# Head-attention products of the second layer: from shared between GpSimd and VectorE to one VectorE instruction per kind and tile

## The chip, the cores and the metric

One core of one Trainium2 chip runs the program. The metric is the device time of one execution in microseconds (us), as the median of the timed runs. TensorE (PE in the profile) multiplies matrices and transposes, VectorE (DVE) does elementwise work and reductions, ScalarE (ACT) does activations and copies, GpSimd (POOL) does elementwise work, and SyncE (SP) issues most DMAs. Each engine has its own instruction stream, and they meet through semaphores.

## The reference

The input is 1024 rows (32 sequences of 32) of 144 features. Two conditioned transformer blocks run one after the other, each with 16 heads of 9 features and an MLP of 576. The first block attends causally along the sequence. The second attends over the heads of each single row, which makes its attention elementwise across rows:

```python
q, k, v = (qkv[:, :, 0], qkv[:, :, 1], qkv[:, :, 2])       # each n t h d, h = 16, d = 9
attn = jnp.einsum('nthd,ntkd->nthk', q * scale, k)          # 16 x 16 for each row
attn = jax.nn.softmax(attn, axis=-1)
out = jnp.einsum('nthk,ntkd->nthd', attn, v)
```

For a row, `attn` needs 16*16*9 = 2304 products and `out` needs 16*9*16 = 2304 products. Everything around it is per row as well: `x + gate * f(norm(x) * (1 + scale) + shift)`, four times (two norms in each block), where `norm` divides by `sqrt(v + EPS)`.

## The kernel before

The rows are cut into 8 tiles of 128, one row per partition. All five engines run a software pipeline written out by hand (`pipeline`, L212): in turn i an engine calls its own `turn(i, have)`, whose steps each work on a tile i - lag, with a lag of 0 to 6. There are 14 turns; 13 are written out and turn 7 is the one pass of a loop. The order inside `turn` is the order on the engine: nothing is moved by a planner. VectorE's `turn` begins at L705, GpSimd's at L328, TensorE's at L1029 and ScalarE's at L459.

Head attention of one tile goes like this. ScalarE copies queries, keys and values from PSUM to `QKV` (L447). The score products `pq` (2304 a partition) are cut into four pieces of four heads, 576 elements each. GpSimd makes pieces 0, 1 and 2 and VectorE piece 3, both with the line at L192 in `head_scores`. VectorE sums each piece over the 9 features (`sum_scores`, L660), takes the maximum over heads and subtracts it. ScalarE takes the exponential into `P1` (L451). The value products `pa` (again 2304) are cut in the same way: pieces 0 to 2 on GpSimd, piece 3 on VectorE, both at L200 in `head_values`, and VectorE sums them over 16 heads (`sum_values`, L686). `heads_context` (L691) multiplies by the inverse sum, and two VectorE transposes (L697, L702) bring the result into the form that TensorE multiplies (`project1`, L1025).

The operands of the two products differ in form. For `pq` the innermost dimension, the 9 features, is contiguous in q, in k and in the output. For `pa` the innermost dimension is the 16 heads: contiguous in P1 and in the output, but 9 floats (36 bytes) apart in v.

GpSimd also computes the inverse root for all four norms (`inverse_root`, L309): `ve` = variance + eps (L312), then `rstd` = ve to the power -0.5 (L314), both 128x1. VectorE's `modulate` (L599) waits for `rstd` and writes `xm`, from which TensorE's transposes and matmuls follow.

The order on VectorE in one turn, cut to what matters: statistics of norms 3 and 0; `centre` 3 and 0; `gate`(0), `residual`(0); `modulate`(3); statistics of norm 1; sum of value piece 0; `variance`(1); value piece 3 and sum of piece 1; `centre`(1); `modulate`(0) and (1); sums of value pieces 3 and 2; score piece 3; `causal_max`; a sum; `causal_shift`; a sum between each of `heads_context`, `heads_to_rows`, `silu_hidden` (L640, L643) and `features_to_rows`; `heads_max`; `gate`(3); `gate`(1), which waits for TensorE's `mlp_out` (L1003) of the tile that `silu_hidden` has just finished; `residual`(1); statistics of norm 2; `gate`(2), which waits for `project1`; `modulate`(2).

TensorE is strictly in order too. Between `modulate`(1) and `silu_hidden` it runs the transposes of `xm`, `hidden`(0), `queries_keys` and `mlp_out`(1); then `transpose_probs` (L950) waits for `silu_hidden` of the tile before, `mlp_out`(0) follows, then `weigh_values` and `project1`, for which `gate`(2) waits.

Of the kernel before, what the change touches and what calls it, by code (L numbers as in the profile page):

```python
# [6 lines left out]
ALU = mybir.AluOpType  # L7
ACT = mybir.ActivationFunctionType
AX = mybir.AxisListType


NSEQ, SEQ, D = 32, 32, 144
H = 16
HD = D // H
P = 128
# [4 lines left out]
HG = 4  # L20
# [9 lines left out]
LO, HI = 0, 64  # L30
SCALE_A = 1
MAX_LAG = 6
POOL_PIECES = 3
WARMUP = 14
LOOP_FROM = 7

# [21 lines left out]
def build(nc, x, cond, w, heads, ones_of_scales, out):  # L58
    ctx = ExitStack()
    with ctx:  # L60
# [12 lines left out]
        QKV = sb("QKV", [P, TILES, 3 * D])  # L73
        P1 = sb("P1", [P, TILES, H * H])
# [55 lines left out]
        pq = sb("pq", [P, H, H, HD])  # L130
        s1 = sb("s1", [P, H, H])
# [4 lines left out]
        pa = sb("pa", [P, H, HD, H])  # L136
        o1 = sb("o1", [P, H, HD])
# [17 lines left out]
        for n in (  # L155

                "cleared built ones act_c dve_c1 dve_c2 dve_c pe_cT act_cT pe_mod0 pe_mod1 pe_mod2 pe_mod3 "
                "act_mod0 act_mod1 act_mod2 act_mod3 split0 split1 rest_ones rest middle warm borders zeros_qkv zeros_behind zeros_up padded w2half "
                "zeroed held "

# [4 lines left out]
                "pe_v act_v pe_qk act_q act_k pe_s dve_mx dve_s act_p "  # L165
                "pe_pT act_pT pe_av dve_rs dve_ctx pe_cxT act_cxT pe_pr0 dve_g0 dve_x0 "
                "pe_up0 act_th dve_h pe_dn0 dve_g1 dve_x1 "
                "pe_qkv act_qkv dve_mx1 dve_e1 act_p1 dve_sum1 dve_ri1 dve_ctx1 dve_y1 dve_y2 pe_pr1 dve_g2 dve_x2 "
                "pe_up1 act_h1 pe_dn1 dve_g3 dve_x3 out "

                "pool_pq dve_pq dve_s1 pool_pa dve_pa dve_o1").split():
            S[n] = sem(n)

        def tile(ap, t):

            return ap[:, bass.ds(t, 1), :].rearrange("p a f -> p (a f)")
# [6 lines left out]

        def chunks(ap, p):
            return ap.rearrange("(k p) n -> p k n", p=p)

        def head_scores(engine, t, piece):

            hs = slice(piece * HG, (piece + 1) * HG)
            q = tile(QKV, t)[:, 0:D].rearrange("p (h d) -> p h d", d=HD)[:, hs, :]  # L190
            k = tile(QKV, t)[:, D:2 * D].rearrange("p (h d) -> p h d", d=HD)
            return engine.tensor_tensor(pq[:, hs], q.unsqueeze(2).broadcast_to([P, HG, H, HD]),  # L192
                                        k.unsqueeze(1).broadcast_to([P, HG, H, HD]), ALU.mult)

        def head_values(engine, t, piece):

            hs = slice(piece * HG, (piece + 1) * HG)
            p = tile(P1, t).rearrange("p (h k) -> p h k", k=H)[:, hs, :]
            v = tile(QKV, t)[:, 2 * D:3 * D].rearrange("p (h d) -> p d h", d=HD)
            return engine.tensor_tensor(pa[:, hs], p.unsqueeze(2).broadcast_to([P, HG, HD, H]),  # L200
                                        v.unsqueeze(1).broadcast_to([P, HG, HD, H]), ALU.mult)

        def first(t):

            return isinstance(t, int) and t == 0
# [65 lines left out]
        def _(pool):  # L271
# [41 lines left out]
                pool.wait_ge(S[f"pool_ve{i}"], t + 1)  # L313
                nc.gpsimd.tensor_tensor(rstd[i][:], ve[i][:], mhalf[:], ALU.pow).then_inc(S[f"rstd{i}"], 1)  # L314

            def score_products(t, piece):
                if not first(t):
                    pool.wait_ge(S["dve_s1"], t * HG)
                pool.wait_ge(S["act_qkv"], t + 1)
                head_scores(nc.gpsimd, t, piece).then_inc(S["pool_pq"], 1)  # L320

            def value_products(t, piece):
                if not first(t):
                    pool.wait_ge(S["dve_o1"], t * HG)
                pool.wait_ge(S["act_p1"], t + 1)
                head_values(nc.gpsimd, t, piece).then_inc(S["pool_pa"], 1)

            def turn(i, have):  # L328

                if have(5):  # L330
                    t = i - 5
                    value_products(t, 1)
                if have(1):
                    t = i - 1
                    inverse_root(t, 0)
                if isinstance(i, int) and i == 0:
                    rest_of_setup()
                if have(3):
                    t = i - 3
                    inverse_root(t, 1)  # L340
                if have(5):
                    t = i - 5
                    value_products(t, 2)
                if have(4):
                    t = i - 4
                    score_products(t, 0)
                    score_products(t, 1)
                    score_products(t, 2)
                if have(3):
                    t = i - 3  # L350
                    inverse_root(t, 2)
                if have(4):
                    t = i - 4
                    value_products(t, 0)
                if have(5):
                    t = i - 5
                    inverse_root(t, 3)
# [161 lines left out]
        def _(dve):  # L519
# [123 lines left out]
                nc.vector.scalar_tensor_tensor(hT[0][0:ML, MC - 1, :], th[0:ML, MC - 1, :], 1.0, bank_c[0:ML, 0:P],  # L643
                                               ALU.add, ALU.mult).then_inc(S["dve_h"], 1)

            def score_products(t, piece):
                dve.wait_ge(S["act_qkv"], t + 1)
                head_scores(nc.vector, t, piece).then_inc(S["dve_pq"], 1)

            def value_products(t, piece):  # L650
                dve.wait_ge(S["act_p1"], t + 1)
                head_values(nc.vector, t, piece).then_inc(S["dve_pa"], 1)

            def sum_scores(t, piece):
                hs = slice(piece * HG, (piece + 1) * HG)
                if piece < POOL_PIECES:
                    dve.wait_ge(S["pool_pq"], t * POOL_PIECES + piece + 1)
                else:
                    dve.wait_ge(S["dve_pq"], t + 1)
                nc.vector.tensor_reduce(s1[:, hs], pq[:, hs], axis=AX.X, op=ALU.add).then_inc(S["dve_s1"], 1)  # L660

            def heads_max(t):
                dve.wait_ge(S["dve_s1"], t * HG + HG)
                nc.vector.tensor_reduce(mx1[:], s1[:], axis=AX.X, op=ALU.max).then_inc(S["dve_mx1"], 1)

            def heads_shift(t):
# [10 lines left out]
                dve.wait_ge(S["dve_sum1"], t + 1)  # L677
                nc.vector.reciprocal(ri1[:], rs1[:]).then_inc(S["dve_ri1"], 1)

            def sum_values(t, piece):  # L680
                hs = slice(piece * HG, (piece + 1) * HG)
                if piece < POOL_PIECES:
                    dve.wait_ge(S["pool_pa"], t * POOL_PIECES + piece + 1)
                else:
                    dve.wait_ge(S["dve_pa"], t + 1)
                nc.vector.tensor_reduce(o1[:, hs], pa[:, hs], axis=AX.X, op=ALU.add).then_inc(S["dve_o1"], 1)  # L686

            def heads_context(t):
                dve.wait_ge(S["dve_ri1"], t + 1)
                dve.wait_ge(S["dve_o1"], t * HG + HG)  # L690
                nc.vector.tensor_tensor(ctx1[:, :, 0:H].rearrange("p d h -> p h d"), o1[:],  # L691
                                        ri1[:].unsqueeze(2).broadcast_to([P, H, HD]), ALU.mult).then_inc(S["dve_ctx1"], 1)

# [11 lines left out]
            def turn(i, have):  # L705
# [32 lines left out]
                if have(4):  # L738
                    t = i - 4
                    heads_sum_inverse(t)  # L740
                    sum_values(t, 0)
                if have(2):
                    t = i - 2
                    variance(t, 1)
                if have(4):
                    t = i - 4
                    value_products(t, 3)
                    sum_values(t, 1)
                if have(2):
                    t = i - 2  # L750
                    centre(t, 1)
# [9 lines left out]
                    modulate(t, 1)  # L761
                if have(4):
                    t = i - 4
                    sum_values(t, 3)
                    sum_values(t, 2)
                if have(3):
                    t = i - 3
                    score_products(t, 3)
                if have(1):
                    t = i - 1  # L770
                    causal_max(t)
                if have(3):
                    t = i - 3
                    sum_scores(t, 3)
                if have(1):
                    t = i - 1
                    causal_shift(t)
                if have(4):
                    t = i - 4
                    heads_context(t)  # L780
                if have(3):
                    t = i - 3
                    sum_scores(t, 0)
                if have(4):
                    t = i - 4
                    heads_to_rows(t)
                if have(3):
                    t = i - 3
                    sum_scores(t, 1)
                if have(2):  # L790
                    t = i - 2
                    silu_hidden(t)
                if have(3):
                    t = i - 3
                    sum_scores(t, 2)
                if have(4):
                    t = i - 4
                    features_to_rows(t)
# [329 lines left out]
```

## Time and profile before

| | |
|---|---|
| time, median of 3 runs | 267.78 us (267.6 to 268.72) |
| span of the profiled execution | 265.8 us |
| what lies around the span (median less span) | 1.98 us |
| DVE busy | 200.4 us (75%), 415 instructions |
| PE busy | 188.2 us (71%) |
| POOL busy | 115.4 us (43%), 145 instructions |
| ACT busy | 101.3 us (38%) |

The profiled execution's own time is not listed apart from the runs; its span is 265.8 us, first to last instruction. Busy time of an instruction in the trace runs from where the engine takes it up to its end, so it includes the time in which it is held by another engine's use of the same memory path. Consecutive instructions of an engine overlap by some hundredths of a microsecond in the trace, so the distance from start to start is a little shorter than the duration.

### The profile page before, as it was taken

Reading aid. Unit: us, or ns where it says so; the run is one execution under the profiler, and the core shown is the slowest. Engines: PE = TensorE matmul, PEld = TensorE weight load, DVE = VectorE, ACT = ScalarE, POOL = GpSimd, SP = SyncE. Lnnn points to the kernel's source line nnn. Section 1 sums busy time; section 2 is a strip of 40 time slices with the busy share of each in tenths; the row PEclk is TensorE's granted clock in tenths of the full one; section 3 lists DMA queues with packets and bytes.
Section 4 is the critical chain, followed back from the end, with each engine's and each line's share of the span. In section 5 each row is a group of like instructions: output and inputs, shape, how many; then the busy total and the mean of one; then the engine's idle time right before and its main releaser. Section 6 shows DMA issues by size and latency. Waiting matters only on the chain.

```text
span 265.8 us, 5557 instructions
## 1 busy us (share of the span) xinstructions
PE 188.2 (71%) x2208; PEld 141.2 (53%) x2208; DVE 200.4 (75%) x415; ACT 101.3 (38%) x228; POOL 115.4 (43%) x145
## 2 busy tenths in 40 slices
PE   7519825789997398798698878877586766634764
PEld 2203604567674296577377657745564652524553
DVE  8247204253889998999999999999979988969510
ACT  2202412627564136257328544743621420602101
POOL 8601001111628904860782378077436908826010
PEclk9955665879999779799979988999979977955957
DMA  5230202120000000000000000000000000000000
GB/s 129 53 94 23 69 30 61 34 72 29 2 0 2 2 0 2 4 0 2 11 2 0 14 2 0 5 11 2 0 14 0 0 2 12 0 12 2 11 0 11
DMA packets 5673, 4.80 MB, mean 18 GB/s; under 512 B 530, under 2 KB 5066, under 8 KB 5648
## 3 DMA queue, kind: packets, MB, share of 16 engines
q1 hardware_dynamic: 5374, 3.95, 5.3%
q10 hardware_dynamic: 274, 0.51, 0.8%
q8 instruction: 17, 0.28, 0.4%
q14 instruction: 8, 0.07, 0.1%
HBM read 3.87 MB, written 0.59 MB: 17 GB/s over the span
## 4 chain that ended last, share of the span: by engine, by line
DVE 40%; PE 28%; SPq 12%; issue 12%; ACT 3%; DMA 3%; POOL 2%; POOLq 0%; DVEq 0%; ACTq 0%
DVE xm L599 10%; DVE o L686 7%; SPq L230 5%; PE bank_g L1025 4%; PE bank_e L1003 4%; DVE pq L192 4%; PE bank_a L922 4%; SPq L228 3%; DVE s L660 3%; PE bank_b L990 3%; PE bank_f L990 3%; DMA w<-in_L_cond_b 3%; DVE st L580 2%; PE bank_b L950 2%; DVE u L592 2%
## 5 line engine op out<-in xcount | busy, mean ns | idle before, releaser
L312 POOL TENSOR_TENSOR ve<-mv,epst 128x1 f32<-128x1 f32 x32 | 12.2, 383 | 130.0 <-DVE mv L585 130.0
L200 POOL TENSOR_TENSOR pa<-P,QKV 128x576 f32<-128x576 f32 x24 | 41.1, 1717 | 4.4 <-ACT P L451 4.4
L599 DVE SCALAR_TENSOR_TENSOR xm<-u,rstd,MOD 128x144 f32<-128x144 f32 x32 | 38.8, 1221 | 3.4 <-POOL rstd L314 3.1
L192 POOL TENSOR_TENSOR pq<-QKV 128x576 f32<-128x576 f32 x24 | 34.7, 1469 | 0.6 <-ACT QKV L447 0.6
L990 PE MATMUL bank_f<-xmT,w 128*128 128x128 f32 x128 | 24.1, 366 | 1.9 <-ACT xmT L394 1.9
L990 PEld LDWEIGHTS bank_f<-xmT,w 128*128 128x128 f32 x128 | 23.0, 275 | 3.3 <-ACT xmT L394 3.3
L660 DVE TENSOR_REDUCE s<-pq 128x64 f32<-128x576 f32 x32 | 23.1, 728 | 0.1
L388 ACT ACTIVATE MOD<-bank_e 128x432 f32<-128x432 f32 x32 | 16.9, 528 | 16.3 <-PE bank_e L883 16.3
L686 DVE TENSOR_REDUCE o<-pa 128x36 f32<-128x576 f32 x32 | 22.5, 726 | 0.0
L883 PE MATMUL bank_e<-stack,tileb 96*128 96x432 bf16 x32 | 13.1, 408 | 10.5 <-DVE stack L562 7.8
L990 PE MATMUL bank_b<-xmT,w 128*128 128x128 f32 x128 | 18.9, 309 | 1.3 <-ACT xmT L394 1.2
L314 POOL TENSOR_TENSOR rstd<-ve,mhalf 128x1 f32<-128x1 f32 x32 | 18.5, 578 | 2.5
L922 PE MATMUL bank_a<-xmT,wqk 128*100 128x128 f32 x128 | 19.4, 315 | 0.1
L990 PEld LDWEIGHTS bank_b<-xmT,w 128*128 128x128 f32 x128 | 17.5, 219 | 3.6 <-ACT xmT L394 3.3
L922 PEld LDWEIGHTS bank_a<-xmT,wqk 128*100 128x100 f32 x128 | 17.5, 197 | 2.1 <-issue 1.3
L1025 PE MATMUL bank_g<-wp,y 32*32 32x144 f32 (+1 forms) x320 | 13.6, 319 | 4.5 <-DVE g L609 4.5
L609 DVE TENSOR_TENSOR g<-bank_g,MOD 128x144 f32<-128x144 f32 x16 | 4.8, 298 | 14.4 <-PE bank_g L1003 10.3
L1011 PE MATMUL bank_e<-wqkv,xmT 128*128 128x432 f32 x32 | 15.0, 596 | 0.5 <-ACT xmT L394 0.5
L394 ACT ACTIVATE xmT<-bank_f 128x256 f32<-128x256 f32 x8 | 3.1, 383 | 30.2 <-PE bank_f L894 30.2
L1003 PE MATMUL bank_e<-w,hT 128*128 128x144 f32 (+1 forms) x80 | 13.0, 317 | 2.1 <-DVE hT L643 2.1
L613 DVE TENSOR_TENSOR X<-X,g 128x144 f32<-128x144 f32 x32 | 13.8, 431 | 0.7
L192 DVE TENSOR_TENSOR pq<-QKV 128x576 f32<-128x576 f32 x8 | 14.3, 1783 | 0.0
(137 smaller groups left out, 375.5 us busy)
## 6 DMA issues: line engine op xcount, KB each, us to landing
out<-X SPq DMA_DIRECT2D x8, 72.0 KB, 1.6
X<-in_x SPq DMA_DIRECT2D x1, 504.0 KB, 5.6
wa<-in_L_cond_Wa SPq DMA_DIRECT2D x1, 486.0 KB
wa<-in_L_cond_ada_w ACTq DMA_DIRECT2D x1, 486.0 KB
w<-in_L_cond_W SPq DMA_DIRECT2D x1, 288.0 KB
w<-in_L_cond_fc_w SPq DMA_DIRECT2D x1, 288.0 KB
w<-in_L_cond_W SPq DMA_DIRECT2D x1, 285.8 KB
w<-in_L_cond_fc_w SPq DMA_DIRECT2D x1, 285.8 KB
```

The lines of the kernel that those rows point to most:

```text
L192: return engine.tensor_tensor(pq[:, hs], q.unsqueeze(2).broadcast_to([P, HG, H, HD]), k.unsqueeze(1).broadcast_to([P, HG, H, HD]), ALU.mult)
L200: return engine.tensor_tensor(pa[:, hs], p.unsqueeze(2).broadcast_to([P, HG, HD, H]), v.unsqueeze(1).broadcast_to([P, HG, HD, H]), ALU.mult)
L314: nc.gpsimd.tensor_tensor(rstd[i][:], ve[i][:], mhalf[:], ALU.pow).then_inc(S[f"rstd{i}"], 1)
L388: nc.scalar.activation(MOD[:, bass.ds(t, 1), 3 * q:3 * q + 3, :].rearrange("p a k f -> p (a k f)"), bank_e[:, 0:3 * D], ACT.Copy).then_inc ...
L599: nc.vector.scalar_tensor_tensor(xm[i][:, 1:1 + D], u[i][:], rstd[i][:], mod(t, 3 * i), ALU.mult, ALU.add).then_inc(S[f"xm{i}"], 1)
L660: nc.vector.tensor_reduce(s1[:, hs], pq[:, hs], axis=AX.X, op=ALU.add).then_inc(S["dve_s1"], 1)
L686: nc.vector.tensor_reduce(o1[:, hs], pa[:, hs], axis=AX.X, op=ALU.add).then_inc(S["dve_o1"], 1)
L922: last = mm(bank_a[0:HI + GW, col:col + P], wqk[:, k, which, j, :], xmT[0][:, k, :], start=k == 0, stop=k == KC - 1)
L990: last = mm(dst, w1[i][:, k, m * P:m * P + cols], xmT[xi][:, k, :], start=k == 0, stop=k == KC - 1)
L1003: last = mm(dst, hT[i][0:r, m, :], w2[i][0:r, m, :], start=m == 0, stop=m == MC - 1)
L1011: last = mm(bank_e[:, 0:3 * D], xmT[2][:, k, :], wqkv[:, k, :], start=k == 0, stop=k == KC - 1)
L1025: last = mm(bank_g[32 * s:32 * s + 32, 0:D], y2[32 * s:32 * s + rows, j, 0:SEQ], wp1[32 * s:32 * s + rows, j, :], start=j == 0, stop=j == 4)
```

## The change

GpSimd loses all six product instructions of each tile and keeps `inverse_root`. VectorE makes all 2304 score products in one instruction where piece 3 stood, and all 2304 value products in one where value piece 3 stood. The four sums of each kind become one instruction over all 16 heads: that of the values after `modulate`(1), that of the scores between `causal_max` and `causal_shift`. The sums that stood between the later steps are gone, and the helpers `head_scores` and `head_values` with them.

```diff
-POOL_PIECES = 3
...
-                "pool_pq dve_pq dve_s1 pool_pa dve_pa dve_o1").split():
+                "dve_pq dve_s1 dve_pa dve_o1").split():
...
-            def score_products(t, piece):
+            def score_products(t):
                 dve.wait_ge(S["act_qkv"], t + 1)
-                head_scores(nc.vector, t, piece).then_inc(S["dve_pq"], 1)
+                q = tile(QKV, t)[:, 0:D].rearrange("p (h d) -> p h d", d=HD)
+                k = tile(QKV, t)[:, D:2 * D].rearrange("p (h d) -> p h d", d=HD)
+                nc.vector.tensor_tensor(pq[:], q.unsqueeze(2).broadcast_to([P, H, H, HD]),
+                                        k.unsqueeze(1).broadcast_to([P, H, H, HD]), ALU.mult).then_inc(S["dve_pq"], 1)
+            def value_products(t):
                 dve.wait_ge(S["act_p1"], t + 1)
+                p = tile(P1, t).rearrange("p (h k) -> p h k", k=H)
+                v = tile(QKV, t)[:, 2 * D:3 * D].rearrange("p (h d) -> p d h", d=HD)
+                nc.vector.tensor_tensor(pa[:], p.unsqueeze(2).broadcast_to([P, H, HD, H]),
+                                        v.unsqueeze(1).broadcast_to([P, H, HD, H]), ALU.mult).then_inc(S["dve_pa"], 1)
+            def sum_scores(t):
+                dve.wait_ge(S["dve_pq"], t + 1)
+                nc.vector.tensor_reduce(s1[:], pq[:], axis=AX.X, op=ALU.add).then_inc(S["dve_s1"], 1)
...
+            def sum_values(t):
+                dve.wait_ge(S["dve_pa"], t + 1)
+                nc.vector.tensor_reduce(o1[:], pa[:], axis=AX.X, op=ALU.add).then_inc(S["dve_o1"], 1)
```

## Rows read from the trace of the kernel before

**Rows 1.** Busy time, share of the span and instructions of each engine.
```profile
PE 188.2 (71%) x2208; PEld 141.2 (53%) x2208; DVE 200.4 (75%) x415; ACT 101.3 (38%) x228; POOL 115.4 (43%) x145
```
**Rows 2.** Chain of waits that ended last, share of the span by engine.
```profile
DVE 40%; PE 28%; SPq 12%; issue 12%; ACT 3%; DMA 3%; POOL 2%; POOLq 0%; DVEq 0%; ACTq 0%
```
**Rows 3.** DVE groups by line and shape: busy us, mean ns, idle before.
```profile
L599 DVE SCALAR_TENSOR_TENSOR xm<-u,rstd,MOD 128x144 f32<-128x144 f32 x32 | 38.8, 1221 | 3.4 <-POOL rstd L314 3.1
L660 DVE TENSOR_REDUCE s<-pq 128x64 f32<-128x576 f32 x32 | 23.1, 728 | 0.1
L686 DVE TENSOR_REDUCE o<-pa 128x36 f32<-128x576 f32 x32 | 22.5, 726 | 0.0
L192 DVE TENSOR_TENSOR pq<-QKV 128x576 f32<-128x576 f32 x8 | 14.3, 1783 | 0.0
L613 DVE TENSOR_TENSOR X<-X,g 128x144 f32<-128x144 f32 x32 | 13.8, 431 | 0.7
L200 DVE TENSOR_TENSOR pa<-P,QKV 128x576 f32<-128x576 f32 x8 | 10.8, 1353 | 0.0
```
**Rows 4.** Timeline of DVE in the steady turns: start us, duration us, operation.
```profile
130.47 1.67 DVE L613 TENSOR_TENSOR X<-X,g 128x144 f32<-128x144 f32 x1
...
133.41 1.17 DVE L200 TENSOR_TENSOR pa<-P,QKV 128x576 f32<-128x576 f32 x1
...
135.44 3.13 DVE L599 SCALAR_TENSOR_TENSOR xm<-u,rstd,MOD 128x144 f32<-128x144 f32 x2
...
139.82 1.86 DVE L192 TENSOR_TENSOR pq<-QKV 128x576 f32<-128x576 f32 x1
...
143.46 0.40 DVE L691 TENSOR_TENSOR ctx<-o,ri 128x144 f32<-128x144 f32 x1
...
145.37 0.68 DVE L640 SCALAR_TENSOR_TENSOR hT<-th,bank_b 128x512 f32<-128x512 f32 x1
...
148.21 0.31 DVE L609 TENSOR_TENSOR g<-bank_e,MOD 128x144 f32<-128x144 f32 x1 [0.38 <-PE bank_e L1003]
...
150.36 0.31 DVE L609 TENSOR_TENSOR g<-bank_g,MOD 128x144 f32<-128x144 f32 x1
150.58 1.74 DVE L599 SCALAR_TENSOR_TENSOR xm<-u,rstd,MOD 128x144 f32<-128x144 f32 x1
...
155.95 0.36 DVE L599 SCALAR_TENSOR_TENSOR xm<-u,rstd,MOD 128x144 f32<-128x144 f32 x1
```
**Rows 5.** Timeline of POOL beside it.
```profile
133.56 1.08 POOL L312 TENSOR_TENSOR ve<-mv,epst 128x1 f32<-128x1 f32 x1 [0.74 <-DVE mv L585]
134.72 0.55 POOL L314 TENSOR_TENSOR rstd<-ve,mhalf 128x1 f32<-128x1 f32 x1
...
137.01 4.05 POOL L192 TENSOR_TENSOR pq<-QKV 128x576 f32<-128x576 f32 x3
```
**Rows 6.** Timeline of POOL and of DVE in turn 10, where they meet.
```profile
223.24 3.35 POOL L200 TENSOR_TENSOR pa<-P,QKV 128x576 f32<-128x576 f32 x2
...
225.76 1.90 DVE L200 TENSOR_TENSOR pa<-P,QKV 128x576 f32<-128x576 f32 x1
```
**Rows 7.** Timeline of PE, the same four transposes in turns 6 and 8.
```profile
146.29 0.66 PE L950 MATMUL bank_b<-ident,p 128*128 128x128 f32 x4 [0.97 <-DVE hT L643]
...
192.33 1.12 PE L950 MATMUL bank_b<-ident,p 128*128 128x128 f32 x4 [2.69 <-DVE hT L643]
```
**Rows 8.** Timeline of DVE in turn 8, and one line of turn 11.
```profile
191.42 0.67 DVE L640 SCALAR_TENSOR_TENSOR hT<-th,bank_b 128x512 f32<-128x512 f32 x1
...
197.79 0.30 DVE L609 TENSOR_TENSOR g<-bank_g,MOD 128x144 f32<-128x144 f32 x1
...
250.05 0.31 DVE L609 TENSOR_TENSOR g<-bank_g,MOD 128x144 f32<-128x144 f32 x1 [1.75 <-PE bank_g L1003]
```
**Rows 9.** Windows: length; PE, PEld, DVE, ACT, POOL busy; granted clock; DMA.
```profile
146.00:148.00 2.00, 1.71 (x14) 1.67 (x14) 1.83 (x6) 1.02 (x3) 0.00 (x0) 1.00 0.00 0
...
192.00:194.00 2.00, 1.67 (x8) 1.67 (x9) 1.88 (x6) 0.51 (x1) 0.00 (x0) 0.52 0.00 0
```

More of the change, by code:

```diff
@@ L185, in chunks @@
             return ap.rearrange("(k p) n -> p k n", p=p)
[L187 to L201, printed above, removed]
         def first(t):
@@ L314, in inverse_root @@
                 nc.gpsimd.tensor_tensor(rstd[i][:], ve[i][:], mhalf[:], ALU.pow).then_inc(S[f"rstd{i}"], 1)
-            def score_products(t, piece):
[L317 to L326, printed above, removed]
             def turn(i, have):
-                if have(5):
-                    t = i - 5
-                    value_products(t, 1)
                 if have(1):
@@ L340, in turn @@
                     inverse_root(t, 1)
[L341 to L348, printed above, removed]
                 if have(3):
@@ L351, in turn @@
                     inverse_root(t, 2)
-                if have(4):
-                    t = i - 4
-                    value_products(t, 0)
                 if have(5):
@@ L644, in silu_hidden @@
                                                ALU.add, ALU.mult).then_inc(S["dve_h"], 1)
-            def score_products(t, piece):
+            def score_products(t):
                 dve.wait_ge(S["act_qkv"], t + 1)
-                head_scores(nc.vector, t, piece).then_inc(S["dve_pq"], 1)
-            def value_products(t, piece):
-                dve.wait_ge(S["act_p1"], t + 1)
[L652 to L660, printed above, removed]
+                q = tile(QKV, t)[:, 0:D].rearrange("p (h d) -> p h d", d=HD)
[3 more added lines that the diff above has]
+            def value_products(t):
+                dve.wait_ge(S["act_p1"], t + 1)
+                p = tile(P1, t).rearrange("p (h k) -> p h k", k=H)
[5 more added lines that the diff above has]
+                nc.vector.tensor_reduce(s1[:], pq[:], axis=AX.X, op=ALU.add).then_inc(S["dve_s1"], 1)
             def heads_max(t):
-                dve.wait_ge(S["dve_s1"], t * HG + HG)
+                dve.wait_ge(S["dve_s1"], t + 1)
                 nc.vector.tensor_reduce(mx1[:], s1[:], axis=AX.X, op=ALU.max).then_inc(S["dve_mx1"], 1)
@@ L678, in heads_sum_inverse @@
                 nc.vector.reciprocal(ri1[:], rs1[:]).then_inc(S["dve_ri1"], 1)
[L680 to L686, printed above, removed]
+            def sum_values(t):
+                dve.wait_ge(S["dve_pa"], t + 1)
+                nc.vector.tensor_reduce(o1[:], pa[:], axis=AX.X, op=ALU.add).then_inc(S["dve_o1"], 1)
             def heads_context(t):
                 dve.wait_ge(S["dve_ri1"], t + 1)
-                dve.wait_ge(S["dve_o1"], t * HG + HG)
+                dve.wait_ge(S["dve_o1"], t + 1)
                 nc.vector.tensor_tensor(ctx1[:, :, 0:H].rearrange("p d h -> p h d"), o1[:],
@@ L740, in turn @@
                     heads_sum_inverse(t)
-                    sum_values(t, 0)
                 if have(2):
@@ L746, in turn @@
                     t = i - 4
-                    value_products(t, 3)
-                    sum_values(t, 1)
+                    value_products(t)
                 if have(2):
@@ L763, in turn @@
                     t = i - 4
-                    sum_values(t, 3)
-                    sum_values(t, 2)
+                    sum_values(t)
                 if have(3):
                     t = i - 3
-                    score_products(t, 3)
+                    score_products(t)
                 if have(1):
@@ L773, in turn @@
                     t = i - 3
-                    sum_scores(t, 3)
+                    sum_scores(t)
                 if have(1):
@@ L780, in turn @@
                     heads_context(t)
-                if have(3):
-                    t = i - 3
-                    sum_scores(t, 0)
                 if have(4):
@@ L786, in turn @@
                     heads_to_rows(t)
-                if have(3):
-                    t = i - 3
-                    sum_scores(t, 1)
                 if have(2):
@@ L792, in turn @@
                     silu_hidden(t)
-                if have(3):
-                    t = i - 3
-                    sum_scores(t, 2)
                 if have(4):
```

## The prediction, made before the changed kernel ran

> **What bounds the kernel now.** I read the busy shares first: the reader is to see that no engine is full, that VectorE is the busiest with 200.4 us and that GpSimd is busy for 43% of the span [rows 1]. Then the chain of waits: VectorE holds 40% of it and TensorE 28%, so neither alone sets the end [rows 2]. Then the groups of VectorE by shape: the same 128x144 operation that ends at about 0.36 us elsewhere has a mean of 1.221 us at L599 [rows 3]. The timelines of VectorE and GpSimd, laid side by side, say why: at 150.58, at 130.47 and twice at 135.44 a VectorE instruction with two SBUF operands ends together with a 576-element piece of GpSimd's [rows 4, 5]. VectorE is held while GpSimd works. Last I read TensorE around `silu_hidden`, and the granted clock there [rows 7, 9]. In the middle of the kernel a turn is 23.9 us (the value product of 133.41 has fellows at 109.50 and 157.30), and VectorE stands idle in it only 0.38 us, before `gate`(1) [rows 4]. So here VectorE's order is the bound, and what it loses to GpSimd is in the bound.
>
> **What goes.** Free durations: `xm` 0.37 us (the free one at 155.95 has 0.36) and `X` 0.31 us, like the multiplications `g` of the same shape [rows 4]. L599 sums to 38.8 us, and 32 at 0.37 would be 11.8: 27.0 us are held time. L613 has 13.8, and 32 at 0.31 are 9.9: 3.9 us [rows 3]. In a steady turn that is 1.74-0.36, 1.67-0.31 and 3.13-0.65, together 5.2 us [rows 4]. For the smaller groups `u` and `ctx`, which have such operands too, I put 1.4 us, an estimate. In all 32.3 us of VectorE's time. The GpSimd work itself goes as well; nothing else waits for it.
>
> **What comes: score products.** A held instruction shows its free run after the holder has ended. In the steady turn GpSimd's three pieces end at 137.01+4.05 = 141.06, and VectorE's piece ends at 139.82+1.86 = 141.68: 0.62 us for 576 elements, 1.07 ns each [rows 4, 5]. A sum over 576 takes 0.73 us [rows 3], so I take 0.74 for the free piece and 0.74 + 1728*1.04 ns = 2.54 us for the whole. Eight times 2.54 is 20.3 us against 14.3: +6.0 us.
>
> **What comes: value products.** The piece at 133.41 takes 1.17 us though GpSimd's `ve` at 133.56 is what waits there, not the other way round (it ends at 134.64, with VectorE's product) [rows 4, 5]. In turn 10 the piece is held until GpSimd ends at 223.24+3.35 = 226.59 and ends at 227.66: 1.07 us for 576 elements, against 0.62 for the score product [rows 6]. So this form streams at about 1.85 ns an element, and the excess is its own. The whole: 1.17 + 3*1.06 = 4.35 us. Bounds: 4*1.17 = 4.68 if nothing is fixed, 1.17+1.80 = 2.97 or even 2.54 if the excess is paid once or never. I take 4.35, as both rows with their different neighbours give the same stream. Eight times 4.35 is 34.8 against 10.8: +24.0 us [rows 3].
> The Trainium skill, page "SBUF - State Buffer" (section on Door 1, the DMA port swizzle), says that SBUF is read in lines of 16 bytes and that an access that moves on to a new line each time pays for it; v is read 36 bytes apart here, and the rows agree. Its page "GPSIMD Engine Reference" (Performance versus the Vector engine) gives VectorE about one cycle an element for such products, whatever the form; by that rule the value product would be 2.55 us, an estimate that the two value rows speak against.
>
> **The sums.** Eight sums of 576 become two of 2304: 0.73+1728*1.04 ns = 2.53 us each. 16 times 2.53 is 40.5 against 45.6: -5.1 us, between -2 (if the slope is 1.09 ns, and the overlap of neighbours counts) and -5.1.
>
> **Ledger of busy time:** -32.3+6.0+24.0-5.1 = -7.4 us.
>
> **New idle time on VectorE.** (a) `gate`(1) waits for `mlp_out`, released by `silu_hidden`: 148.21-145.37 = 2.84 us [rows 4]. One sum (an estimate of 0.66 from start to start, from its 0.73 [rows 3]) stood in between as cover and has been moved ahead; the wait of 0.38 becomes 1.04. Seven turns: +4.6 us. (b) `variance`(1) now stands ahead of the long product, and `ve`, which reads two SBUF operands, is held until its end, as from 133.56 to 134.64 [rows 5]. Then 0.05 for `ve`, 0.08, `rstd` 0.55 and 0.09 to VectorE: 0.77 us after the product, of which `centre`(1) and `modulate`(0) cover 0.47. Eight times 0.3: +2.4 us. Queued behind the waiting `modulate`(1) is all the rest of the turn, and TensorE's transposes with it. At worst GpSimd does not get in between these two either and waits 0.6 more; at best nothing. (c) `heads_to_rows` needs `ctx` (0.40 long [rows 4]) and a sum no longer stands between: 0.19 each, +1.4. (d) In turns 9 to 11 a product, then its sum, stand directly together: about 0.1 five times, +0.5. Together +8.9, so +1.5 us of VectorE time. Against that, in turn 11 the late products run beside TensorE's way to `gate`(3), where VectorE has 1.75 us idle [rows 8]: -1.8. Without anything else the change is worth -0.3 us: what GpSimd no longer holds up pays for what VectorE now does itself. In the steady turn the same sum is -5.2-0.3+3.2+0.7+0.7+0.3+0.2 = -0.4.
>
> **What TensorE's clock makes of it.** TensorE gets `xm` from `modulate`(1), works about 6.7 us (from 138.6 to 146.29-0.97 = 145.32) and waits for `silu_hidden`: 0.97 us [rows 4, 7]. From `modulate`(1) to `silu_hidden` VectorE takes 6.80 us (138.57 to 145.37). Afterwards it is 2.45 (sum) +2.46 (product) +0.60+2.45+0.60+0.43+0.39 = 9.38 us, so TensorE idles 0.97+2.58 = 3.5 us at this place, with 6.7 us of the same work ahead of it. Turn 8 shows such a place: idle 2.69 us, the granted clock just behind it is 0.52 where it is 1.00 in turn 6 (2.4 to 1.2 GHz), and the four transposes take 1.12 instead of 0.66 [rows 7, 9]. There `silu_hidden` to `gate`(2) is 197.79-191.42 = 6.37 us; in the steady turn it is 150.36-145.37 = 4.99 [rows 4, 8]. So a fall costs 1.38 us on the path, since both gates stand behind it. Turns 4 to 7 now run at full clock there; turns 8 and 9 fall already. I charge 1.2 on average, as a fall that comes late costs a part only: 4*1.2 = +4.8 us (bounds 0 and 5.5). Low clock in `hidden`(1) and in `queries_keys` stays hidden: TensorE waits for `silu_hidden` anyhow.
>
> **Sum:** 265.8-0.3+4.8 = 270.3 us of span. What lies around a span was 1.98 us (267.78-265.8; the profiled execution's own time isn't listed), so 272.3; I say 272.2.
>
> **Rivals.**
> - *The clock stays up.* For it: TensorE's busy time ahead of the gap is unchanged and dense. Against it: 3.5 us is longer than the gap that brought the fall in turn 8. Then 265.8-0.3+1.98 = 267.5 us, no change. This decides it: below about 0.9 us a turn the whole is no longer slower by 0.5%. With it goes the case that only one or two of the turns fall (269).
> - *Faster: the value product streams like the score product.* 2.54 instead of 4.35 us, eight times, in a place that nothing covers: -14.5 us, so 258 with the clock's cost and 253 without. It would decide already at 3.8 us. The value rows speak against it [rows 4, 6]. The rule for it is that of the Trainium skill's page "GPSIMD Engine Reference", named above.
> - *Slower still.* The value product at 4.68 us (+2.6) and GpSimd's root held behind `centre`(1) and `modulate`(0) too (8*0.3, half of the worst): 272.2+5.0 = 277 us. That `ve` gets in right at the product's end at 134.64 speaks against it.
> - *The change doesn't do what it says*, that is, VectorE is held by the small root operations as by the pieces. At 133.56 and 134.72 nothing is held for long by them [rows 5]; 2%.
>
> **Chances and range.** The forecast 0.58, clock up 0.20, faster product 0.05, my free durations or the holds wrong in the good sense (264 to 266) 0.07, slower still 0.08, the last 0.02. Half a percent, 1.3 us, is what can be told from no change here: faster is below 266.4, slower above 269.1. Faster 0.14, same 0.21, slower 0.65. The range reaches from the clock-up case to halfway to the slower one: 266.8 to 274.8.
>
> **What would show it.** GpSimd busy near 35 us. L599 with a mean near 0.4 us. Value product near 4.35 and score product near 2.54 us. `ve` of norm 1 with a duration near 4 us. A wait of `gate`(1) for TensorE of 1 us, or 2.5 in turns where the clock fell, and a granted clock of about 0.5 just behind `silu_hidden` in turns 4 to 7. VectorE busy near 193 us. The forecast is wrong if that clock stays at 1.00, or if the value product is below 3.8 us.

## The result, and the profile after

The changed kernel takes 275.15 us, the median of four runs (272.18 to 276.91), beside 268.25 us for the kernel before on the same chip. The ratio is 1.0243 with a 95% interval of 1.0156 to 1.0331: slower, by about 6.5 us (the interval reaches from 1.6 to 3.3%). Four more runs later gave 275.54 us and 1.0262 (1.0185 to 1.0339). The profiled execution is the slowest of the first four, 276.91 us with a span of 275.1, and a second profiled execution, with a span of 274.2 us, has turns of the same length within 0.1 us, so what is read off the turns below holds for both.

The page of the changed kernel, part 1, answers to [rows 1]:

```profile
PE 195.9 (71%) x2208; PEld 147.4 (54%) x2208; DVE 196.7 (71%) x367; ACT 101.6 (37%) x228; POOL 59.4 (22%) x97
```

GpSimd has lost half of its busy time, and VectorE, which took over 48 of its instructions' work, is less busy than before: 196.7 against 200.4 us. TensorE has the same 2208 matmuls and is 7.7 us busier. That is the first sign of where the time went.

The groups of VectorE and of GpSimd by shape (busy us, mean ns) answer to [rows 3]:

```profile
L614 DVE TENSOR_TENSOR pa<-P,QKV 128x2304 f32<-128x2304 f32 x8 | 34.3, 4291 | 0.0
L607 DVE TENSOR_TENSOR pq<-QKV 128x2304 f32<-128x2304 f32 x8 | 20.4, 2549 | 0.0
L641 DVE TENSOR_REDUCE o<-pa 128x144 f32<-128x2304 f32 x8 | 20.4, 2547 | 0.1
L619 DVE TENSOR_REDUCE s<-pq 128x256 f32<-128x2304 f32 x8 | 20.4, 2545 | 0.1
L556 DVE SCALAR_TENSOR_TENSOR xm<-u,rstd,MOD 128x144 f32<-128x144 f32 x32 | 11.7, 367 | 4.7 <-POOL rstd L297 4.6
L570 DVE TENSOR_TENSOR X<-X,g 128x144 f32<-128x144 f32 x32 | 9.8, 305 | 0.7
...
L295 POOL TENSOR_TENSOR ve<-mv,epst 128x1 f32<-128x1 f32 x32 | 30.8, 964 | 199.1 <-DVE mv L542 199.1
```

The holds are gone: `xm` has a mean of 0.367 us where it had 1.221. The value product costs 4.29 us, 1.7 times the score product of as many elements. GpSimd's 128x1 addition has a mean of 0.96 us: now it is GpSimd that is held, once a turn, by the value product.

The timeline of VectorE in turn 6 of the changed kernel (start us, duration us) answers to [rows 4]:

```profile
135.06 4.32 DVE L614 TENSOR_TENSOR pa<-P,QKV 128x2304 f32<-128x2304 f32 x1
139.31 0.36 DVE L549 SCALAR_TENSOR_TENSOR u<-X,mv,MOD 128x144 f32<-128x144 f32 x1
139.59 0.36 DVE L556 SCALAR_TENSOR_TENSOR xm<-u,rstd,MOD 128x144 f32<-128x144 f32 x1
140.11 0.37 DVE L556 SCALAR_TENSOR_TENSOR xm<-u,rstd,MOD 128x144 f32<-128x144 f32 x1 [0.16 <-POOL rstd L297]
140.39 2.54 DVE L641 TENSOR_REDUCE o<-pa 128x144 f32<-128x2304 f32 x1
142.86 2.55 DVE L607 TENSOR_TENSOR pq<-QKV 128x2304 f32<-128x2304 f32 x1
...
149.81 0.65 DVE L597 SCALAR_TENSOR_TENSOR hT<-th,bank_b 128x512 f32<-128x512 f32 x1
...
153.96 0.31 DVE L566 TENSOR_TENSOR g<-bank_e,MOD 128x144 f32<-128x144 f32 x1 [2.38 <-PE bank_e L946]
...
156.10 0.31 DVE L566 TENSOR_TENSOR g<-bank_g,MOD 128x144 f32<-128x144 f32 x1
```

GpSimd beside it, which answers to [rows 5]:

```profile
135.22 4.22 POOL L295 TENSOR_TENSOR ve<-mv,epst 128x1 f32<-128x1 f32 x1 [0.39 <-DVE mv L542]
139.53 0.55 POOL L297 TENSOR_TENSOR rstd<-ve,mhalf 128x1 f32<-128x1 f32 x1
```

The turn from 124.98 to 149.81 takes 24.8 us against 23.9. `gate`(1) waits 2.38 us for TensorE where it waited 0.38. The addition `ve` of norm 1, started 0.16 us behind the value product, ends 0.06 us after it, and the root behind it comes 0.16 us late for `modulate`(1).

TensorE at the same place, from its timeline, answers to [rows 7]:

```profile
145.83 1.39 PE L946 MATMUL bank_g<-w,hT 128*128 128x144 f32 x10
150.71 1.11 PE L893 MATMUL bank_b<-ident,p 128*128 128x128 f32 x4 [3.48 <-DVE hT L600]
151.61 2.31 PE L946 MATMUL bank_e<-w,hT 128*128 128x144 f32 x10
```

and the windows there (length; busy us of PE, PEld, DVE, ACT, POOL; granted clock; DMA) answer to [rows 9]:

```profile
148.00:150.00 2.00, 0.00 (x0) 0.00 (x0) 1.97 (x5) 0.91 (x2) 0.00 (x0) 1.00 0.00 0
150.00:152.00 2.00, 1.29 (x6) 1.30 (x7) 1.58 (x5) 0.56 (x3) 0.00 (x0) 0.52 0.00 0
```

TensorE has nothing to do for 3.48 us, then the granted clock goes from 1.00 to 0.52 of 2.4 GHz, that is to 1.2 GHz, and the transposes and `mlp_out` that VectorE is waiting for take 1.11 and 2.31 us where they took 0.66 and 1.39. The distance from `silu_hidden` to `gate`(2) in turns 4 to 7 is 6.43, 6.52, 6.29 and 7.16 us; before it was 5.01, 4.99, 4.99 and 4.86.

### The profile page after: what moved, and what is told of

It is laid out like the page before. It is cut to its first block, busy times and chain, and to the rows that moved or that the text cites. A ratio compares the mean times of both kernels' runs of the same rounds, so it can differ in the third digit from the quotient of the medians.

```text
span 275.1 us, 5419 instructions
## 1 busy us (share of the span) xinstructions
PE 195.9 (71%) x2208; PEld 147.4 (54%) x2208; DVE 196.7 (71%) x367; ACT 101.6 (37%) x228; POOL 59.4 (22%) x97
## 4 chain that ended last, share of the span: by engine, by line
DVE 36%; PE 23%; POOL 13%; SPq 11%; issue 10%; DMA 3%; ACT 2%; POOLq 0%; ACTq 0%; DVEq 0%
POOL ve L295 10%; DVE o L641 7%; DVE pq L607 7%; PE bank_e L946 5%; SPq L213 5%; PE bank_g L968 4%; SPq L211 3%; POOL rstd L297 3%; DVE pa L614 3%; DVE xm L556 3%; DMA w<-in_L_cond_b 3%; PE bank_b L893 2%; PE bank_a L865 2%; DVE st L537 2%; SPq L225 2%
## 5 line engine op out<-in xcount | busy, mean ns | idle before, releaser
L295 POOL TENSOR_TENSOR ve<-mv,epst 128x1 f32<-128x1 f32 x32 | 30.8, 964 | 199.1 <-DVE mv L542 199.1
L614 DVE TENSOR_TENSOR pa<-P,QKV 128x2304 f32<-128x2304 f32 x8 | 34.3, 4291 | 0.0
L345 ACT ACTIVATE MOD<-bank_e 128x432 f32<-128x432 f32 x32 | 16.9, 529 | 21.0 <-PE bank_e L826 20.9
L893 PE MATMUL bank_b<-ident,p 128*128 128x128 f32 x32 | 7.0, 357 | 19.6 <-DVE hT L600 19.6
L641 DVE TENSOR_REDUCE o<-pa 128x144 f32<-128x2304 f32 x8 | 20.4, 2547 | 0.1
L619 DVE TENSOR_REDUCE s<-pq 128x256 f32<-128x2304 f32 x8 | 20.4, 2545 | 0.1
L607 DVE TENSOR_TENSOR pq<-QKV 128x2304 f32<-128x2304 f32 x8 | 20.4, 2549 | 0.0
L946 PEld LDWEIGHTS bank_e<-w,hT 128*128 128x128 f32 (+1 forms) x80 | 15.3, 267 | 1.5 <-issue 1.5
L893 PEld LDWEIGHTS bank_b<-ident,p 128*128 128x128 f32 x32 | 4.7, 180 | 21.0 <-DVE hT L600 20.9
L968 PEld LDWEIGHTS bank_g<-wp,y 32*32 32x32 f32 (+1 forms) x320 | 10.3, 121 | 10.5 <-DVE g L566 8.6
L946 PE MATMUL bank_g<-w,hT 128*128 128x144 f32 (+1 forms) x80 | 13.3, 320 | 2.5 <-ACT hT L414 2.5
```

The source lines that it names most:

```text
L295: nc.gpsimd.tensor_tensor(ve[i][:], mv[i][:, 1:2], epst[:], ALU.add).then_inc(S[f"pool_ve{i}"], 1)
L345: nc.scalar.activation(MOD[:, bass.ds(t, 1), 3 * q:3 * q + 3, :].rearrange("p a k f -> p (a k f)"), bank_e[:, 0:3 * D], ACT.Copy).then_inc ...
L607: nc.vector.tensor_tensor(pq[:], q.unsqueeze(2).broadcast_to([P, H, H, HD]), k.unsqueeze(1).broadcast_to([P, H, H, HD]), ALU.mult).then_in ...
L614: nc.vector.tensor_tensor(pa[:], p.unsqueeze(2).broadcast_to([P, H, HD, H]), v.unsqueeze(1).broadcast_to([P, H, HD, H]), ALU.mult).then_in ...
L619: nc.vector.tensor_reduce(s1[:], pq[:], axis=AX.X, op=ALU.add).then_inc(S["dve_s1"], 1)
L641: nc.vector.tensor_reduce(o1[:], pa[:], axis=AX.X, op=ALU.add).then_inc(S["dve_o1"], 1)
```

## The experiments

Theory A is the prediction's: what GpSimd no longer holds up about pays for VectorE's new work, and the loss comes from TensorE's clock, which falls while TensorE waits for `silu_hidden`. Theory B: the loss is VectorE's added work, and the clock has no part in it.

**The changed kernel again.** 

> The changed kernel once more, beside the kernels that it is compared with. The first four runs of it lay between 272.18 and 276.91 us. Theory A (TensorE's clock falls while it waits for silu_hidden, and where the fall lands differs from execution to execution): a spread of some us again, median 272 to 276. Theory B (the loss is VectorE's own added work, the clock has no part): the spread should be as small as that of the kernel before, 1.2 us.

275.54 us, 274.58 to 276.7. The kernel before ran 13 times beside it and lay between 264.95 and 272.21, a spread larger than the changed kernel's. So the spread tells nothing between the theories; what I expected of it was no test.

**TensorE kept at work.** The only edit, on TensorE:

```diff
                     mlp_out(t, 1)
+                if have(5) and have(2):
+                    for _ in range(13):
+                        mm(bank_f[:], warm[:, 0:P], warm[:], start=True, stop=True)
                 if have(2):
                     t = i - 2
                     transpose_probs(t)
```

> The changed kernel with 13 bf16 matmuls of zeros, 512 columns each, on TensorE between mlp_out(1) and transpose_probs of its turns 5 to 9, where it waits for silu_hidden; their result is read by nothing. Theory A: the granted clock stays at 1.00 behind silu_hidden, silu_hidden to gate(2) goes back from about 6.4 to 5.0 us in five turns, so 5 to 7 us less than the changed kernel, 267 to 270 us, and a spread near that of the kernel before. Theory B: no change, 272 to 276 us.

268.97 us in ten runs (267.34 to 270.57), 6.6 us less than the changed kernel beside it. TensorE's turns 5 to 9 stand beside VectorE's turns 4 to 8; turns are counted by VectorE below. TensorE's timeline of this kernel, turn 6:

```profile
144.85 2.75 PE L999 MATMUL bank_f<-warm 128*128 128x512 bf16 x12
148.28 0.66 PE L893 MATMUL bank_b<-ident,p 128*128 128x128 f32 x4 [0.68 <-DVE hT L600]
148.78 1.39 PE L946 MATMUL bank_e<-w,hT 128*128 128x144 f32 x10
```

and its window there, with the clock at 1.00:

```profile
148.00:150.00 2.00, 1.72 (x14) 1.67 (x14) 1.16 (x5) 1.02 (x3) 0.00 (x0) 1.00 0.03 8
```

More work on TensorE, and the kernel is faster: `silu_hidden` to `gate`(2) is back at 4.97 us in turns 4 to 6 and 4.83 in 7 and 8, and the turn is 23.29 us, less than the 23.9 of the kernel before. VectorE's instructions are the same in both. So the clock's fall is the cause of the loss: without it the change is within about 1% of no change (ratio 1.0066, 1.0023 to 1.0109).

The filled kernel is not free of falls, though. In the five filled turns, 4 to 8, the distance is 8.4 us shorter in all than in the changed kernel. In turn 9, which has no filler, it is 6.34 us against 4.42, since there the clock fell behind a wait of 2.65 us. TensorE's line there, and the window behind it:

```profile
216.19 2.74 PE L946 MATMUL bank_e<-w,hT 128*128 128x144 f32 x10 [2.65 <-DVE hT L600]
...
217.00:219.00 2.00, 2.00 (x13) 1.72 (x15) 0.04 (x1) 0.00 (x0) 0.00 (x0) 0.50 0.00 0
```

8.4 less 1.9 is about the 6.6 us that the medians show. The filler also took away the fall of turn 8, which the kernel before has too (6.37 us against 4.83), and turn 9 costs 0.8 us more than in the kernel before (6.34 against 5.52). With both set right, an estimate, the change without new falls costs about 1.5 us and not the 0.8 between the medians.

**The same filler in the kernel before,** 11 matmuls a turn. It was meant for TensorE's turns 7, 8 and 9. The trace shows 22 weight loads of the filler, all in TensorE's turns 8 and 9, which stand beside VectorE's turns 7 and 8; turn 7 had none. 

> The kernel before with 11 bf16 matmuls of zeros on TensorE between mlp_out(1) and transpose_probs of its turns 7, 8 and 9, only the last of which had a long idle stretch (2.69 us, ahead of 192.33) with a fallen clock behind. Theory A: that one wait goes from 6.4 back to 5.0 us: 1 to 2 us less than the kernel before. Theory B: no change.

269.38 us, ratio 1.0039 (0.9988 to 1.009): no change, where 1 to 2 us less were expected. The trace shows a gain and a loss. In VectorE's turn 8 `silu_hidden` to `gate`(2) fell from 6.37 to 4.86 us as expected. In turn 7, where TensorE had only about 1 us to spare, the filler ran on to 172.97, past `silu_hidden`, and the same distance rose from 4.86 to 6.04. The filler stood in a turn too many, and this run does not show what the fall of turn 8 alone costs the whole kernel. TensorE in turn 7:

```profile
170.65 2.32 PE L1056 MATMUL bank_f<-warm 128*128 128x512 bf16 x10
172.81 0.60 PE L950 MATMUL bank_b<-ident,p 128*128 128x128 f32 x4
```

**The sum of the scores under the wait.** Of the changed kernel only the order on VectorE is edited:

```diff
                     causal_max(t)
-                if have(3):
-                    t = i - 3
-                    sum_scores(t)
...
                     causal_shift(t)
...
                     silu_hidden(t)
+                if have(3):
+                    t = i - 3
+                    sum_scores(t)
...
                     features_to_rows(t)
```

> The changed kernel with the sum of the score products moved from ahead of causal_shift to behind silu_hidden; nothing else. It puts 2.45 us of VectorE's work under the wait of gate(1), and silu_hidden comes 2.45 us sooner after modulate(1), so TensorE's idle stretch shrinks from about 3.5 to about 1.1 us. Theory A: the clock stays up, the wait of gate(1) (2.4 us with the fallen clock) is gone, each of some five turns is 2.2 to 2.6 us shorter: 260 to 265 us. Theory B: VectorE has the same work to do and only the plain wait of 1.0 us is covered: 268 to 271 us.

258.69 us, ratio 0.9645 (0.9553 to 0.9738), 17 us less than the changed kernel and better than I expected. VectorE's timeline of it:

```profile
138.26 0.65 DVE L597 SCALAR_TENSOR_TENSOR hT<-th,bank_b 128x512 f32<-128x512 f32 x1
138.84 0.27 DVE L600 SCALAR_TENSOR_TENSOR hT<-th,bank_c 64x128 f32<-64x128 f32 x1
139.03 2.53 DVE L619 TENSOR_REDUCE s<-pq 128x256 f32<-128x2304 f32 x1
...
142.21 0.28 DVE L566 TENSOR_TENSOR g<-bank_g,MOD 128x144 f32<-128x144 f32 x1
142.42 0.28 DVE L566 TENSOR_TENSOR g<-bank_e,MOD 128x144 f32<-128x144 f32 x1
```

The same instruction of 2.53 us now stands where VectorE was idle, and `gate`(1) waits for nothing. It also lets `silu_hidden` start sooner, so TensorE waits 1.15 us for it in turns 5 and 6 and keeps its clock in turns 4 to 7 (in turn 8, after 2.88 us, it fell). A turn is 22.3 us. Beside the 24.8 us of the changed kernel and the 23.3 of the filled one, that is 1.5 us a turn for the clock and 1.0 for the wait.

**The values laid out for the product.** On ScalarE, which writes them, and on VectorE, which reads them:

```diff
-                nc.scalar.activation(tile(QKV, t), bank_e[:, 0:3 * D], ACT.Copy).then_inc(S["act_qkv"], 1)
+                nc.scalar.activation(tile(QKV, t)[:, 2 * D:3 * D].rearrange("p (d h) -> p d h", h=H),
+                                     bank_e[:, 2 * D:3 * D].rearrange("p (h d) -> p d h", d=HD), ACT.Copy)
+                nc.scalar.activation(tile(QKV, t)[:, 0:2 * D], bank_e[:, 0:2 * D], ACT.Copy).then_inc(S["act_qkv"], 1)
...
-                v = tile(QKV, t)[:, 2 * D:3 * D].rearrange("p (h d) -> p d h", d=HD)
+                v = tile(QKV, t)[:, 2 * D:3 * D].rearrange("p (d h) -> p d h", h=H)
```

> The changed kernel with ScalarE writing the values into QKV as 9 features of 16 heads (two instructions in place of one), so that the innermost dimension of all operands of the value product is contiguous; nothing else. Theory 1 (the 36 byte steps in v make the value product 4.3 instead of 2.55 us): product at 2.55 us, eight times 1.75 us less, 259 to 263 us. Theory 2 (the form of the broadcast or of the output makes it slow, not the steps): product stays at 4.3 us, time 272 to 277 us.

The groups of this kernel:

```profile
L616 DVE TENSOR_TENSOR pa<-P,QKV 128x2304 f32<-128x2304 f32 x8 | 20.1, 2518 | 0.0
...
L406 ACT ACTIVATE QKV<-bank_e 128x288 f32<-128x288 f32 x8 | 3.3, 415 | 0.0
L404 ACT ACTIVATE QKV<-bank_e 128x144 f32<-128x144 f32 x8 | 2.3, 286 | 1.5 <-PE bank_e L956 1.5
```

The product takes 2.52 instead of 4.29 us with the same broadcast and the same output, so theory 1 holds: the 36 byte steps through v are what it paid for. ScalarE pays 0.18 us for it (0.415+0.286 against 0.526). The kernel took 264.14 us (259.04 to 265.17), a little above the 263 expected. Its turns are 23.0 us where the clock falls and 21.5 where it does not.

**Both edits.** 

> The changed kernel with both edits that helped apart: the score sum behind silu_hidden, and the values laid out by ScalarE as 9 features of 16 heads. Apart they gave about -16.5 and -11 us against the changed kernel. Theory A: the sum edit takes away the wait and the clock's fall, the layout edit takes 1.75 us of VectorE's time a tile; they act at different places, so they add: 245 to 251 us. Rival: with a turn of some 20.4 us TensorE's own work of 20 us a turn becomes the bound, and the second edit gives only a part: 252 to 256 us.

247.83 us, ratio 0.9242 (0.9155 to 0.9329). The turn is 20.5 us. The two edits add: apart they gave 16.9 and 11.4 us, together 27.7. TensorE still waits 0.87 us for `silu_hidden` in turns 6 and 7, so its order is not yet the bound there.

**Each product moved alone,** from the kernel before. 

> The kernel before with the score products alone made by VectorE in one instruction with one sum; the value products stay shared as before. Theory A: a hold of 1.1 us is gone, the product costs 0.7 more, the cover of gate(1) is gone (0.7) and ctx stands bare (0.2), so VectorE's turn is 0.3 to 0.5 us longer; modulate(1) to silu_hidden grows by about 1.4 us, so that the clock falls in some turns: 269 to 274 us. Theory B (score and value products matter by their price alone): score products are as cheap on VectorE as the holds that they end, so 264 to 268 us, and the whole loss comes from the value products.

> The kernel before with the value products alone made by VectorE in one instruction with one sum; the score products stay shared as before. Theory A: holds of 3.9 us a turn are gone, the product costs 3.2 more, the root wait 0.3, sums -0.15, and the cover of gate(1) stays: 0.3 to 0.6 us a turn less; modulate(1) to silu_hidden grows by 1.1 us, so the clock may fall in a turn or two: 264 to 270 us. Theory B: 3.2 us dearer product, so slower than before, 270 to 276 us.

Scores alone: 276.92 us, ratio 1.0364 (1.0279 to 1.0449), 3 us above the expected range. Values alone: 257.15 us; two runs of 254.39 and 254.77 at a mean granted clock of 0.85, two of 259.53 and 259.97 at 0.82. Theory B ranked the two the wrong way round: the dearer product is the one that pays. I was wrong too by 7 us on the values. VectorE's group and timeline in that kernel show what I had missed:

```profile
L192 DVE TENSOR_TENSOR pq<-QKV 128x576 f32<-128x576 f32 x8 | 8.2, 1031 | 0.0
...
130.00 1.43 DVE L590 SCALAR_TENSOR_TENSOR xm<-u,rstd,MOD 128x144 f32<-128x144 f32 x1 [0.16 <-POOL rstd L314]
131.34 2.54 DVE L676 TENSOR_REDUCE o<-pa 128x144 f32<-128x2304 f32 x1
133.81 0.74 DVE L192 TENSOR_TENSOR pq<-QKV 128x576 f32<-128x576 f32 x1
```

GpSimd's three score pieces run from 129.94 to 133.91. While VectorE does its sum, which has one input, they hold nobody, and VectorE's own score piece comes when they are ending: 0.74 us instead of 1.86. They still hold `modulate`(1) once. And the small sums of the score pieces stay where they were, one of them under the wait of `gate`(1). A turn is 22.0 us. With the scores alone moved, the pieces of the values go on holding `xm` and `X` (means 1.056 and 0.432 us), and the cover of `gate`(1) is lost: its wait is 1.05 us and a turn 24.2 in the profiled execution. That one is the fastest of its four, 272.86 us, with the clock up in turns 4 to 7 and a mean granted clock of 0.851. The other three, 275.87 to 278.11 us, have 0.811 to 0.817, so more of their time ran at the low clock; where, no trace shows. So the moves do not add: -11.0 and +8.8 us apart, +7 together. With the values moved, moving the scores as well costs about 18 us.

**The holds priced by themselves.** The kernel before without GpSimd's 48 product instructions. 

> The kernel before with GpSimd's 48 product instructions left out (VectorE sums pieces that hold ones; VectorE's own two pieces a tile stay). It prices the holds alone. Theory A: VectorE's busy time falls by 32 us for the held operations of the steps, and by 8 more for its own held pieces, to some 160 us, L599 to a mean of 0.37 us; TensorE's 20 us a turn becomes the bound, 235 to 245 us. Rival (the holds are cheap, their time would be idle otherwise): busy time falls but the time stays above 255 us.

Its groups of VectorE:

```profile
L587 DVE SCALAR_TENSOR_TENSOR xm<-u,rstd,MOD 128x144 f32<-128x144 f32 x32 | 11.4, 366 | 3.4 <-POOL rstd L314 3.0
...
L200 DVE TENSOR_TENSOR pa<-P,QKV 128x576 f32<-128x576 f32 x8 | 9.4, 1181 | 0.0
L192 DVE TENSOR_TENSOR pq<-QKV 128x576 f32<-128x576 f32 x8 | 6.0, 748 | 0.0
```

226.01 us, ratio 0.843 (0.835 to 0.851), a turn of 18.0 us. VectorE's busy time fell to 162.0 us, although two memsets of 1.98 us were added at the start so that the sums have something to read; the mean of `xm` fell to 0.366 (L599 before, L587 here), its own score piece from 1.783 to 0.748. The holds thus cost about 42 us of the kernel before (268.15-226.01), and the page books about as much as VectorE's busy time (200.4-162.0+4.0). My floor of 235 was wrong: TensorE's 20 us a turn contained its own slow clock and was no bound. In the turn of the kernel before that ends at 145.37 it is busy for 20.1 us at a mean granted clock of 0.93, and here for 17.9 us of an 18.0 us turn at 1.00. So TensorE is full here, and without that limit the holds might have been worth more.

**One instruction or four.** The changed kernel with each product and sum cut into four pieces in place. 

> The changed kernel with each product and each sum as four instructions of 576 elements in the same place, all on VectorE. It prices the merging. By start to start of 0.66 to 0.68 (score, sums) and 1.08 (values) a turn should be 0.4 to 0.7 us longer, so 278 to 281 us against 275. Rival (the fixed part of an instruction is hidden behind the one ahead of it): no change.

283.87 us, ratio 1.058 (1.046 to 1.070). The merging is worth 8 to 9 us (against 275.15 and 275.54), more than I expected. Each of the four operations takes about 0.2 us longer in pieces (4.51 against 4.32 for the values), and as three of them lie between `modulate`(1) and `silu_hidden`, TensorE's idle stretch grows to 4.05 us.

**The best version.** The values moved, their layout changed, the scores left shared. 

> The kernel before with the value products alone moved to VectorE, and ScalarE laying the values out as 9 features of 16 heads; score products stay shared. Theory A: on top of the move of the values (257.15 us) the product falls from 4.28 to 2.52 us, with VectorE as the bound: a turn of 21.97 becomes 20.2 us, 242 to 246 us. Rival (TensorE's order or the late end of GpSimd's three score pieces, now nearer, takes part of it): 247 to 252 us.

245.72 us (245.03 to 246.51), ratio 0.9168 (0.9091 to 0.9245): 8% faster than the kernel before and 29 us faster than the changed one. Its turn is 20.05 us.

## Where the prediction was right and where it missed, point by point

- *Direction and size.* Forecast 272.2 us, slower; measured 275.15. The median lies 0.35 us above the end of the range, 274.8; the ratio of 1.0243 on the 267.78 us that the prediction started from is 274.3, inside it. It ran too low by 2 to 3 us.
- *What goes.* L599 was to fall to 11.8 us of busy time and fell to 11.7, L613 to 9.9 and fell to 9.8. Right.
- *The products.* 4.35 and 2.54 us forecast, 4.29 and 2.55 measured. The rival of the fast value product fell with that; the layout run shows that it would have come true with contiguous values. The Trainium skill ("SBUF - State Buffer", Door 1: The DMA port swizzle) says that each access that crosses to a new 16 byte line pays a penalty. The layout run agrees: 2.52 us contiguous, 4.29 us in steps of 36 bytes.
- *The sums.* 2.53 us forecast, 2.55 measured. Right.
- *The ledger of busy time missed.* It gave -7.4 us and the page shows -3.7. Count times mean, summed over all groups of VectorE, did fall, by 9.0 us (223.6 to 214.6). But neighbours overlap in the trace, and the busy time counts an overlap once: it is 23.2 us below that sum with 415 instructions and 17.9 below it with 367. So 5.3 us of the fall do not reach the busy time. A ledger that adds durations across a change in the number of instructions has to go from start to start. The estimate for one steady turn, which did, gave -0.4 us and the filled kernel shows -0.6.
- *New waits.* The root of norm 1 behind the product: `ve` was to be held to the product's end, and was (4.22 us); its wait was put at 0.3, and from the start of `centre`(1) to that of `modulate`(1) there are 0.80 us where two free operations would take 0.55. Right. `gate`(1) at 1.04 us without the clock: 1.04 in the filled kernel's turns 5 to 7. Right.
- *GpSimd's busy time missed.* It was put near 35 us and is 59.4. The same prediction had `ve` of norm 1 held for about 4 us in every tile, and eight such holds alone are over 30 us (L295 has 30.8 us of busy time). The mechanism was right; the sum left it out. It costs nothing beyond the wait above.
- *The clock.* TensorE's idle stretch was put at 3.5 us and is 3.48. That the clock falls there was the forecast's main bet, the windows show that it falls, and the filler shows that the fall costs the kernel its time. The price was too small. I took 1.38 us from the one full fall of the kernel before and charged 1.2. The four turns paid 1.42, 1.53, 1.30 and 2.30 us, 6.55 together against 4.8 (in turn 7 the low clock lasted over `project1` as well). So the term came out 1.75 us too low, of the 2 to 3 us that the forecast was short. In the profiled execution the last MLP ran low for longer too: its `gate`(2) to its `gate`(3) took 12.3 us, against 11.0 before and 9.95 in the second profiled execution.
- *The rival of the clock that stays up* is the filled kernel. It was priced at 267.5 us and measured 268.97. As worked out above, the change without new falls costs about 1.5 us by the medians and was put at -0.3, so this part of the sum was too low as well.

## What to carry to other kernels

A wait of one engine for another has a second price when the one that is waited for is TensorE and had itself been idle before: where its clock had fallen in that idle time, its work on the critical path ran at half clock here. Before moving work between engines, look on both sides of each tight hand-over, at what covers the wait and at how long TensorE idles ahead of it; here the same 2.5 us sum, placed on the other side of one instruction, was worth 17 us. And busy time can be somebody else's time: where two engines end together again and again, compare an operation's mean with its shortest of the same shape.

## What the runs showed that I had not expected

- The holds cost about 42 us of 268, measured with GpSimd's products left out, though no view lists them as a wait: VectorE's operations are booked as busy while they are held.
- The holding engine matters by what the other one does meanwhile. A sum with one input (2.54 us) ran at full speed beside GpSimd's products, so shared work costs little if GpSimd's pieces fall under VectorE's sums (the kernel with the values alone moved).
- Whether the clock falls is not decided by the length of the idle stretch alone: after 2.34 us it stayed up in three turns of the profiled scores-only kernel, whose TensorE took 0.66 and 1.39 us there, and after 2.69 us it was down in the kernel before [rows 7]. In the kernel with only the values' layout changed, after 3.18 us, the transposes still took 0.66 us while `mlp_out` right behind them took 2.46 and 2.55 us in two turns and 1.39 in the one between. What decides it beyond the length was not settled.
